# Linear attention: a pair's transposes, queries and outer sums spread over four tiles, with buffers of their own; second norm with one double root

**Profiler page.** One profiled execution on the slowest core, in us unless ns is written; L12 is line 12 of the kernel. 1 busy time (PEld: TensorE's weight loads), 2 busy tenths in 40 slices (PEclk: granted clock), 3 DMA queues, 4 the chain that ended last, 5 costly groups with the idle time before them and its releaser, 6 DMA issues.

```text
span 253.5 us, 7312 instructions
## 1 busy us (share of the span) xinstructions
PE 211.7 (84%) x2828; PEld 137.2 (54%) x2836; DVE 173.6 (69%) x417; ACT 154.2 (61%) x277; POOL 145.0 (57%) x199
## 2 busy tenths in 40 slices
PE   8977889878788795896988898979799899889992
PEld 3644546355555454564666666754466466455661
DVE  4135656876484836749796687947977974999686
ACT  2478765567855574494555555568666578566670
POOL 6830000134565863377258887647789884876771
PEclk9999999999999999897699999999999999999997
DMA  2566200000000000000000000000000010000010
GB/s 44 122 153 172 71 3 3 3 0 3 4 3 0 3 3 0 3 5 0 3 0 3 0 3 0 4 3 1 3 3 1 0 23 4 0 20 3 3 23 21
DMA packets 8396, 4.51 MB, mean 18 GB/s; under 512 B 7556, under 2 KB 7852, under 8 KB 8364
## 3 DMA queue, kind: packets, MB, share of 16 engines
q1 hardware_dynamic: 8364, 4.06, 6.7%
HBM read 3.53 MB, written 0.52 MB: 16 GB/s over the span
## 4 chain that ended last, share of the span: by engine, by line
PE 35%; DVE 27%; issue 12%; ACT 10%; POOL 8%; SPq 6%; DMA 1%; DVEq 0%; POOLq 0%; ACTq 0%
PE bank L1367 33%; DVE shared L1328 2%; POOL stat L349 2%; DVE nmx L1118 2%; POOL oTx L486 1%; DMA w1s<-in_w1r_dram 1%; DVE L L1295 1%; POOL shared L419 1%; ACT early L665 1%; DVE oT L1148 1%; ACT qT L801 1%; ACT oT L650 1%; DVE nmr L1127 1%; DVE shared L958 1%; SPq L238 1%
## 5 line engine op out<-in xcount | busy, mean ns | idle before, releaser
L1367 PE MATMUL bank<-early 64*64 64x256 f32 (+5 forms) x556 | 58.2, 355 | 12.0 <-DVE early L848 3.0
L419 POOL TENSOR_TENSOR shared<-shared 128x512 f16<-128x512 f32 x44 | 51.3, 1165 | 17.2 <-ACT shared L786 14.5
L1367 PEld LDWEIGHTS bank<-early 64*64 64x64 f32 (+3 forms) x556 | 31.1, 127 | 30.4 <-ACT early L552 5.5
L1328 DVE SCALAR_TENSOR_TENSOR shared<-bank,qT 128x512 f32<-128x512 f32 x44 | 29.7, 688 | 12.4 <-ACT qT L801 11.8
L349 POOL TENSOR_TENSOR stat<-stat,neghalf 128x4 f32<-128x4 f32 x14 | 14.2, 1014 | 38.2 <-DVE stat L933 36.4
L786 ACT CAST shared<-shared 128x512 f16<-128x512 f32 x44 | 27.0, 614 | 12.1 <-DVE shared L1328 12.1
L801 ACT ACTIVATE qT<-bank 128x512 f32<-128x512 f32 x44 | 26.3, 597 | 10.5 <-PE bank L1367 10.3
L486 POOL TENSOR_TENSOR oTx<-oT,oTx 128x512 f16<-128x512 f32 x16 | 18.7, 1169 | 21.6 <-ACT oTx L656 21.5
L1367 PE MATMUL bank<-onehot,w3h 128*128 128x512 f16 x88 | 26.3, 380 | 3.6 <-DVE shared L1328 3.5
L1367 PE MATMUL bank<-qT,shared 64*64 64x128 f32 (+1 forms) x320 | 20.7, 337 | 9.1 <-DVE shared L958 5.7
L1367 PE MATMUL bank<-onehot,w1h 128*128 128x512 f16 x88 | 26.2, 380 | 0.3 <-ACT qT L801 0.3
(11 more groups left out here) (235 smaller groups left out, 452.4 us busy)
## 6 DMA issues: line engine op xcount, KB each, us to landing
early<-in_tcn_w_dram SPq DMA_DIRECT2D x2, 320.0 KB, 4.2
w1s<-in_w1m_dram SPq DMA_DIRECT2D x2, 256.0 KB, 3.6
qT<-in_w3m_dram SPq DMA_DIRECT2D x2, 256.0 KB, 3.5
out_dram<-L SPq DMA_DIRECT2D x8, 64.0 KB, 1.7
qw<-in_attn_q_dram SPq DMA_DIRECT2D x4, 64.0 KB, 2.5
hTs<-in_w2m_dram SPq DMA_DIRECT2D x1, 256.0 KB
cos<-in_cos_t_dram SPq DMA_DIRECT2D x2, 96.0 KB, 2.6
sin<-in_sin_t_dram SPq DMA_DIRECT2D x2, 96.0 KB, 2.1
```

The lines of the kernel that those rows point to most:

```text
L419: nc.gpsimd.tensor_tensor(hhx[:, i, 1, :], hh[:, u % RING, :], hhx[:, i, 0, :], ALU.subtract).then_inc(S["lo_ready"], 1)
L1328: V_.scalar_tensor_tensor(hh[:, u % RING, :], bank[B_BANK[u % 2]][:, :], HH_SCALE / FFN_SCALE, sil[:, u % 2, :], ALU.mult, ALU.mult).then_ ...
L1367: return nc.tensor.matmul(out_, l_, r_, start=a, stop=z, skip_group_check=skip)
```

**Timings so far.**

| | before |
|---|---|
| median of 3 | 254.31 us |
| profiled execution, its own time | 255.38 us |
| its span in the trace | 253.5 us |
| TensorE matmul busy | 211.7 us (84%) |
| VectorE busy | 173.6 us (69%) |
| ScalarE busy | 154.2 us (61%) |
| GpSimd busy | 145.0 us (57%) |
| granted TensorE clock, mean | 0.974 |
| granted clock in slices 17, 19 and 20 of 40 (6.3 us each) | 0.8, 0.7, 0.6; 0.9 or more in nearly all others |

**Computes.**

```python
h = tok_ref(x)                                  # log_softmax of a 6-layer causal conv tower
h = h + attn_ref(layernorm(h), Q, E)
h = h + ffn_ref(layernorm(h), ...)              # rmsnorm, q/k/v, rotary, softmax attention, top-2 of 8 experts

def attn_ref(s, Q, E):                          # s: (8, 256, 64), 8 heads
    qs = einsum('bti,hij->bhtj', s, Q)
    Omega = einsum('bhtj,buj->bhtu', qs, s) * tril(ones)
    es = einsum('hij,buj->bhui', E, s)
    return einsum('bhtu,bhui->bti', Omega, es)
```

**Change tried.** Normed rows, turned rows and outer sums get a buffer for each of the four pairs (`sd`, `sTd`, `Ms`), so that the waits for a free one go. The next pair's transposes, queries and outer sums go to other tiles of the loop. The second norm of pairs 0 to 2 takes the form that pair 3 had: the inverse roots of the variance and of the square after the norm are taken in one GpSimd instruction on two columns, its operations spread over other tiles. The first projection moves from tile 11 to tile 10, the table load for Exp from tile 11 to tile 12, and the last two subtractions of pair 0's exact parts from tile 12 to tile 13.

```diff
-        s2 = sb("s2", [P, 2, 4, 2, V])
+        s2 = sb("s2", [P, 2, 4, V])
-        sTd = shared[:, 0:1024].rearrange("p (x t) -> p x t", x=2)
-        Ms = shared[:, 1024:1792].rearrange("p (x b k u) -> p x b k u", x=2, k=3, u=C)
+        sTd = shared[:, 0:2048].rearrange("p (x t) -> p x t", x=PAIRS)
+        Ms = shared[:, 2048:3584].rearrange("p (x b k u) -> p x b k u", x=PAIRS, k=3, u=C)
+        sd = shared[:, 3584:5632].rearrange("p (x a d v) -> p x a d v", x=PAIRS, a=4, d=2)
-        QUERY_BANK = ((2, 3, 2, 3), (3, 0, 3, 0), (3, 0, 3, 0), (0, 0, 0, 1))
+        QUERY_BANK = ((2, 3, 2, 3), (3, 0, 3, 0), (3, 0, 3, 0), (0, 1, 0, 1))
@@ GpSimd
-            def variance2_root(p):
-                inverse_root(12, 11, p, "var2_ready", "rstd2_ready")
-            def last_roots():
-                g4 = slice(TILES - 4, TILES)
-                pool.wait_ge(S["var2_ready"], PAIRS)
+            def second_roots(p):
+                g4 = slice(4 * p, 4 * p + 4)
+                pool.wait_ge(S["var2_ready"], p + 1)
                 nc.gpsimd.tensor_tensor(stat[:, 13:15, g4], stat[:, 11:13, g4],
                                         neghalf[:, 0:4].unsqueeze(1).to_broadcast([P, 2, 4]), ALU.pow) \
                     .then_inc(S["rstd2_ready"], 1)
-            def square2_root(p):
-                inverse_root(6, 5, p, "q1_ready", "rinv_ready")
...
                 if g:
                     low_rows(g - 1)
-                if s == 0 and p + 1 < PAIRS:
-                    first_split(p + 1)
-                if s == 0 and p >= 2:
-                    second_split(p - 2)
+                if g == 0:
+                    first_split(1)
+                if g == 2:
+                    variance_root(2)
+                if g == 3:
+                    first_split(2)
                 if g == 4:
                     first_h(0)
-                if s == 1 and p:
-                    first_h(p)
-                if s == 2 and p:
-                    variance2_root(p - 1)
-                if s == 3:
-                    if p:
-                        square2_root(p - 1)
-                    if p + 2 < PAIRS:
-                        variance_root(p + 2)
+                    variance_root(3)
+                if g == 5:
+                    first_h(1)
+                if g == 6:
+                    first_split(3)
+                if g == 7:
+                    second_roots(0)
+                if g == 8:
+                    second_split(0)
+                if g == 9:
+                    first_h(2)
+                if g == 11:
+                    second_roots(1)
+                    first_h(3)
+                if g == 12:
+                    second_split(1)
+                if g == 14:
+                    second_roots(2)
+            low_rows(TILES - 1)
             second_split(2)
-            low_rows(TILES - 1)
             pair_parts(1)
-            last_roots()
+            second_roots(3)
@@ ScalarE
-                if s == 2 and p + 1 < PAIRS:
+                if g == 2:
+                    q_out(1, 0)
+                o_out(g)
+                if g in (1, 4, 8):
+                    sixteen_turned(g // 4 + 1)
+                    turned_rows(g // 4 + 1)
+                if g == 1:
+                    exponentials(2)
+                    exponentials(3)
+                if g == 2:
+                    q_out(1, 1)
+                    q_out(1, 2)
+                    q_out(1, 3)
+                if g in (9, 13):
+                    h_rows(p - 2)
+                if g in (5, 9):
                     q_out(p + 1, 0)
-                o_out(g)
-                if s == 1 and p + 1 < PAIRS:
-                    sixteen_turned(p + 1)
-                    turned_rows(p + 1)
-                if s == 1 and p >= 2:
-                    h_rows(p - 2)
+                    q_out(p + 1, 1)
+                if g in (6, 10):
+                    q_out(p + 1, 2)
+                    q_out(p + 1, 3)
+                if g in (3, 7, 11):
+                    outer_out(p + 1)
                 if g == 13:
                     first_copies()
-                if s == 2 and p + 1 < PAIRS:
-                    q_out(p + 1, 1)
-                    outer_out(p + 1)
-                    q_out(p + 1, 2)
-                    q_out(p + 1, 3)
-                if g == 2:
-                    exponentials(2)
-                    exponentials(3)
...
-                if g == 11:
+                if g == 12:
                     nc.scalar.activation(warm[:, :], vcol[:, :], ACT.Exp)
@@ VectorE: ln0_c without the waits for shl_ready and o_ps; the second norm
-            def ln2_c(p):
+            def second_rows(p):
                 g4 = slice(4 * p, 4 * p + 4)
                 dve.wait_ge(S["rstd2_ready"], p + 1)
-                link(V_.tensor_tensor(xf[:, g4, :], cenB[:, :, :], bc4(stat[:, 12, g4]), ALU.mult))
-                link(V_.tensor_tensor(stat[:, 10, g4], stat[:, 12, g4], stat[:, 12, g4], ALU.mult))
-                link(V_.tensor_tensor(stat[:, 10, g4], stat[:, 10, g4], stat[:, 9, g4], ALU.mult))
-                V_.tensor_scalar(stat[:, 5, g4], stat[:, 10, g4], 1.0 / V, 1e-6, ALU.mult, ALU.add) \
-                    .then_inc(S["q1_ready"], 1)
-            def ln2_d(p):
-                g4 = slice(4 * p, 4 * p + 4)
-                dve.wait_ge(S["rinv_ready"], p + 1)
+                link(V_.tensor_tensor(xf[:, g4, :], cenB[:, :, :], bc4(stat[:, 13, g4]), ALU.mult))
                 if p:
                     dve.wait_ge(S["hsplit_ready"], p)
-                V_.tensor_tensor(hrB[:, :, :], xf[:, g4, :], bc4(stat[:, 6, g4]), ALU.mult) \
+                V_.tensor_tensor(hrB[:, :, :], xf[:, g4, :], bc4(stat[:, 14, g4]), ALU.mult) \
                     .then_inc(S["hr_ready"], 1)
...
                 mask_omega(g)
+                if g == 0:
+                    ln0_c(1)
                 if g == 1:
                     ln0_a(2)
                     exp_sum(0)
+                    ln0_a(3)
                     exp_sum(1)
-                    ln0_a(3)
                 if g == 2:
                     ln0_b(2)
                 if g == 3:
                     exp_sum(2)
                     exp_sum(3)
+                    ln0_c(2)
+                if g == 4:
+                    ln0_b(3)
+                if g in (5, 9, 13):
+                    ln2_a(p - 1)
+                    second_centre(p - 1)
+                if g == 5:
+                    link(V_.memset(nms[:, :, :, :], 0.0))
+                if g == 13:
+                    exact_parts_end()
                 if g == 6:
-                    link(V_.memset(nms[:, :, :, :], 0.0))
-                if s == 0 and p + 1 < PAIRS:
-                    ln0_c(p + 1)
+                    ln0_c(3)
+                if g in (6, 10, 14):
+                    second_bases(p - 1)
+                if g == 8:
+                    second_rows(0)
+                if g == 11:
+                    rotary(0)
                 if g == 12:
+                    second_rows(1)
                     exact_parts()
-                if s == 0 and p >= 2 or g == 5:
-                    ln2_a(p - 1)
-                if s == 1 and p:
-                    ln2_b(p - 1)
-                if s == 2 and p:
-                    ln2_c(p - 1)
-                if s == 3 and p:
-                    ln2_d(p - 1)
-                if s == 3 and p >= 2:
-                    rotary(p - 2)
-                if g == 7:
-                    ln0_b(3)
+                if g == 15:
+                    rotary(1)
+                    second_rows(2)
@@ TensorE
-                if s == 2 and p + 1 < PAIRS:
-                    query(p + 1, 0)
+                if g == 2:
+                    query(1, 0)
                 carried(g, 0)
                 if g + 1 < TILES:
                     omega(g + 1)
                 carried(g, 1)
                 attend(g)
-                if s == 1 and p + 1 < PAIRS:
-                    prep(p + 1)
-                if s == 1 and p >= 2:
+                if g in (1, 4, 8):
+                    prep(g // 4 + 1)
+                if g in (9, 13):
                     rows(p - 2)
-                if s == 2 and p + 1 < PAIRS:
-                    query(p + 1, 1)
+                if g in (5, 9):
+                    query(p + 1, 0)
+                if g in (6, 10):
+                    query(p + 1, 2)
+                if g == 2:
+                    query(1, 1)
+                if g in (3, 7, 11):
+                    outer_sums(p + 1)
+                if g in (10, 14):
+                    qkv(p - 2)
                 if g:
                     project(g - 1)
-                if s == 2 and p + 1 < PAIRS:
-                    outer_sums(p + 1)
-                    query(p + 1, 2)
+                if g in (5, 9):
+                    query(p + 1, 1)
+                if g in (6, 10):
                     query(p + 1, 3)
-                if g in (11, 14):
-                    qkv(p - 2)
+                if g == 2:
```

(49 more changed lines are left out.)

7 lines of the change are left out of this document (removed).

**Estimate beforehand.** The prediction took the loop of VectorE mask, attend matmuls and ScalarE eviction, which each next tile waits for, as the bound. Removed waits of 6.4 us less costs of 0.8 and 0.3 us gave 5.3 us net: 249.0 us, range 246.0 to 252.3.

**Effect.** The kernel now needs 3.7% less time.

The changed kernel takes 245.09 us (median of 4; 244.22 to 245.34) against 254.34 us before: ratio 0.9631, 95% interval 0.9604 to 0.9659.

A forecast was written before the change was run, and what follows sets the result against it.

The forecast's parts named there:

- the second norm was priced as a cost: Linear-attention loop: two single roots become one double root, off the path for pairs 0 and 1, costing 0.8 us for pair 2.
- The late projection: Tiles 11 to 12: VectorE's and then TensorE's wait for the first projection goes with it one tile earlier, 2.5 us gained.
- The spread: Tile loop: queries spread over tiles fill some waits for ScalarE's eviction, about 1 us gained.
- the earlier transposes: Tile loop: waits of queries right behind their transposes go for two pairs, 1.3 us gained.
- The residual add ahead of mask 13: Before mask 13: the add's wait for tile 11's projection, which left TensorE idle, goes; 0.8 us gained.
- The first scores: End of the loop: pair 1's rotary, behind the second norm's row, no longer holds these scores; about 0.8 us gained.
- The exponentials moved ahead of pair 1's queries: Tile loop: two exponentials placed ahead of these queries cost 0.3 us.
- The pair-2 double root: Tile 14: this root stands ahead of the low half that project waits for, costing 0.8 us.
- The rival: Tiles 3, 6, 14: GpSimd's waits, some 1.6 us each, reach project and the eviction loop; 255.5 us; chance of slower 0.05.
- The clock: Slices behind the loop: fewer idle gaps may lift the granted clock from 0.7 and 0.6; in the range, not the sum.

**Why the prediction had the direction right and the size wrong.**

The prediction said 249.0 us, range 246.0 to 252.3; measured were 245.09 us. The forecast gain was 5.3 us, the measured one 9.25 us.

**The main cause.** Each tile of the attention loop waits for its mask on VectorE, which works in order. The change cuts the pieces of VectorE work that stand ahead of one mask, and TensorE's pieces are spread to fit. The largest part of the gain is the second norm's. Before, centre, squares and sum of a finished pair stood together ahead of the masks of tiles 6, 10 and 14, and VectorE's waits for two single roots on GpSimd ahead of later masks; now the squares and what follows stand behind those masks, and VectorE waits for a double root once in the loop, for 0.42 us. With the whole second norm put back as it was, and everything else as changed, the kernel took 252.91 us, 7.8 us more than the 245.09 us of the changed kernel; with only its form put back, 252.26 us (7.2 us). Both are upper figures: in the first VectorE also waited 5.45 us for a projection in tile 8, which it does in neither kernel, and in the second the residual adds of pairs 1 and 2 stood in the same block as the squares, which they didn't before. That the place of the work decides is shown by one more run: with the double root kept and nothing but the squares and what follows moved ahead of the mask, the kernel took 254.57 us (9.5 us more). Ahead of mask 6 that block of VectorE work is 5.0 us long, 3.1 us in the kernel before, so its 9.5 us show the mechanism and not the price.

Two other parts cost less when put back alone: the first projection in tile 11 in place of 10 gave 248.10 us (3.0 us), and the queries, outer sums and transposes bunched as before gave 247.50 us (2.4 us). With the 7.8 us these add up to 13.2 us, more than the 9.25 us of the change; upper figures or not, the parts aren't independent. The other way round it shows as well: in the old kernel the norm's change alone gave 2.8 us (251.41 us), and the early projection alone gave nothing (254.09 us); the spread was not run alone there. All of the change but the norm gave 1.4 us.

Part of the reason why they need each other can be read from the clock. With either alone TensorE still waited once for a late mask, 2.68 and 2.84 us, and behind that wait the granted clock was 0.50 and 0.52 for 5 us. From mask 12 to the first row maximum the same 192 or 193 matmuls were busy for 12.8 us in both of these kernels, and for 10.60 us at a clock of 1.00 in the changed kernel with the late projection. With the norm's change and the early projection together, and the rest bunched as before, no wait of TensorE for a mask in the loop was over 0.6 us and the clock stayed at 1.00.

**The step that failed: the second norm was priced as a cost.** The prediction weighed its double root (1.63 us against 1.01 us for a single one) as off the path for two pairs and 0.8 us for the third, and gave the new places of VectorE's operations no gain. The norm's change was worth 2.8 us by itself, and undoing it beside the rest cost 7.2 to 7.8 us. It was missed because I summed only the waits that TensorE's timeline showed above some tenths of a microsecond. From mask 4 to mask 8 these were all under 0.7 us, and yet that stretch fell from 15.87 to 13.79 us, and to 13.81 us with the norm's change alone. The distance from mask to mask pointed at it: 5.74 us from tile 5 to 6 and from 7 to 8, beside 2.1 to 2.3 us for the tiles between. The waits for the single roots stood in VectorE's rows of the kernel before as well, ahead of masks 8, 11 and 15:

```profile
78.71 0.42 DVE L1021 TENSOR_TENSOR qw<-xf,stat 128x256 f32<-128x256 f32 x1 [2.81 <-POOL stat L349]
...
90.56 0.42 DVE L1010 TENSOR_TENSOR xf<-qw,stat 128x256 f32<-128x256 f32 x1 [2.30 <-POOL stat L349]
...
91.49 0.69 DVE L958 TENSOR_TENSOR shared<-bank,trimul 128x512 f32<-128x512 f32 x1
...
109.79 0.43 DVE L1010 TENSOR_TENSOR xf<-qw,stat 128x256 f32<-128x256 f32 x1 [2.30 <-POOL stat L349]
```

In the changed kernel the place of the squares weighed more than these waits. With its two single roots back, VectorE waited 2.27 us for one between masks 6 and 7, and these masks were 4.49 us apart, no more than the 4.64 us of the changed kernel, where the squares stand between them; and with the double root kept and the squares put back, all of the gain was lost. In the kernel before the waits may have counted for more: masks 10 and 11 are 0.93 us closer now and masks 14 and 15 1.12 us, where two of them stood. No run parts roots and squares there, and what the double root is worth alone stays open. The first norm of pair 3 (about 2 us of VectorE work ahead of mask 8 before, now in tile 4), the buffers, and the moved table load and exact parts were not tried alone either.

**The late projection, priced at 2.5 us.** As a part of the whole it was about right: 3.0 us. Masks 11 and 12 came to stand 3.01 us apart, 7.93 us before. But the prediction took it as a gain that stands by itself, and by itself it gave nothing: mask 12 came 2.4 us sooner and mask 12 to the first row maximum took 2.1 us longer. The exact parts of the rotary then ran beside GpSimd's subtractions (one of VectorE's took 1.40 us in place of 0.56, another 1.24 in place of 0.28), and TensorE waited 2.84 us for mask 13, 0.80 us before. The larger loss came behind it, ahead of mask 15, where VectorE waited 3.71 us for a single root, 2.30 us before; that wait goes only with the norm's change. The changed kernel gives some of it back too: with the projection late, the stretch from mask 12 to the first maximum was 13.19 us, and it is 15.05 us as changed.

**The spread and the earlier transposes, priced at 1.0 and 1.3 us.** Together 2.3 us; bunched again they cost 2.4 us. The size was right. The reason is only in part borne out: bunched, the wait for turned rows that was priced at 0.7 us for each of two pairs was 0.24 and 1.05 us.

**The residual add ahead of mask 13, priced at 0.8 us.** This gain didn't come. The 1.42 us that VectorE stood before that add were taken for a wait for tile 11's projection; the row puts them down to no releaser, but TensorE's matmuls of that projection end 0.1 us before the add, so the reading holds. The add no longer stands there, and yet TensorE's wait at that mask was 0.80 us and is 0.88 us, and masks 12 and 13 are 5.03 us apart, 4.56 us before: the rows of pair 1 and the first exact parts now stand there. One multiply of these rows took 1.39 us, 0.42 us for the same one in tile 8; it began 0.05 us after a GpSimd subtraction had, so the interference told below cost about 1 us ahead of this mask.

**The first scores, priced at 0.8 us.** Their wait of 1.85 us for the rotary is gone, but from mask 15 to the first row maximum it is 4.73 us, 4.74 us before, so no gain shows there: VectorE now waits 1.00 us for TensorE.

**The costs.** The exponentials moved ahead of pair 1's queries were priced at 0.3 us. Masks 1 and 2 are 0.33 us further apart (3.44 us, now 3.77 us), but masks 2 and 3 are 0.34 us closer (3.39 us, now 3.05 us), so no cost is left; no run had this move alone. The pair-2 double root left TensorE waiting 0.53 us for a low half, priced at 0.8 us. The rival, that GpSimd's waits for bases and roots would reach TensorE several times over and make the kernel 255.5 us, did not come: of all the loop's low halves TensorE waited for those of the last two tiles, 0.68 us in all.

**The clock.** It was left in the range only. The matmuls of the kernel before ran at a granted clock of 0.89 from mask 12 to the first maximum and at 0.79 for 16 us behind it; after, both are 1.00. Behind that maximum this cost little: the rest of the kernel is only 0.60 us shorter. Its two levels are 1.2 and 2.4 GHz, so that 0.50 is the lower one held throughout. It fell behind TensorE waits for VectorE, three times to 0.50 to 0.52 over 5 us: 2.69 and 1.85 us in the kernel before, 2.84 us with the early projection alone, 2.68 us with the norm's change alone, 1.83 and 2.41 us with the norm's old form, 2.45 us with the whole norm as before, 2.44 and 2.64 us with the squares put back. With the squares put back, four tiles' matmuls were busy for 14.73 us at a mean of 0.80, and for 11.89 us at 1.00 in the changed kernel, so a late mask can cost more than the wait itself. No fall followed waits of 1.61 us (changed kernel), 1.71 us (early projection alone), 1.83 us (whole norm as before), 2.02 us (squares put back) and 2.33 us (late projection), so the length of the wait alone doesn't decide it; what does was not tested. The Trainium skill, "TensorE: Matmul & The Clock Gate", section "Part 1: The HAM clock gate (the 'warmup' mystery)", says that the default state is throttled, that activity releases the throttle, and that 1.2 GHz is the idle one of two states. The traces agree in direction: wherever the clock fell in the loop, one of TensorE's longer waits stood ahead, though not every such wait brought a fall.

**What to carry to other kernels.**

In a loop where one engine's short operation gates another, list that engine's work between two gating operations and compare it with what the other has to do in that time; the interval from gate to gate shows a loss that the rows of idle time leave out. Where the second norm's work stood, ahead of a gate or behind it, was worth more here (2.8 us added alone, over 7 us undone) than respreading the matmuls (2.4 us undone). Undo the parts of such a change one by one in the new kernel as well as adding them in the old one: a part that gives nothing alone (the early projection) can be worth 3 us beside the others. And check that an undone part puts back no more than the old kernel had.

**What the runs showed of the hardware.**

A VectorE operation that begins beside a GpSimd one can take two and a half to over four times its time. A subtraction of 128x384 float32 with both inputs in SBUF took 0.56 us alone and 1.40 us when it began 0.27 us after a GpSimd subtraction of 1.25 us had; it ended 0.42 us after that one. A smaller one took 0.28 us alone and 1.24 us. In the changed kernel four operations on 128x256 float32 that take 0.42 us alone took 0.71, 0.98, 1.37 and 1.39 us when they began beside a GpSimd subtraction of 1.16 us, and each ended 0.27 or 0.28 us after it, whenever it had begun. It looks like standing still until GpSimd has done, and not like two engines at half speed. The Trainium skill, "SBUF — State Buffer", section "Who interferes with whom", has this as a rule: a VectorE instruction with two SBUF inputs and a GpSimd instruction that reads SBUF exclude each other, and the later one waits for the whole of the first. These rows agree with it. The prediction had not counted it in: moving VectorE's work to another tile also moves it beside or away from GpSimd's low halves.
